# Rounding the feed-forward weights of a two-layer decoder: two of six chunks on GpSimd, later places on VectorE, zero fillers

**Trace summary.** How to read it: one execution, slowest core, us unless ns; L and a number is a source line. 1 busy time by engine, 2 the same in 40 slices (tenths; PEclk the granted TensorE clock), 3 DMA queues, 4 the chain that set the end, 5 groups by cost and what they waited for, 6 DMA issues and landing times.

```text
span 226.2 us, 4863 instructions; the slowest of 8 cores (224.0 to 226.2 us)
## 1 busy us (share of the span) xinstructions
PE 203.3 (90%) x1837; PEld 151.3 (67%) x1837; DVE 172.3 (76%) x388; ACT 121.1 (54%) x285; POOL 59.8 (26%) x88
## 2 busy tenths in 40 slices
PE   0289999999899897999999998898899999999993
PEld 0136778884367475888888886684455669888481
DVE  2789659888739699868898999974999985831464
ACT  2764376435494267888877775333284214364171
POOL 4114079001131304433453333333040010330100
PEclk9999999999999999999999999999999999999999
DMA  6998999940006308997999830000000000000001
GB/s 149 209 206 176 272 267 333 325 132 25 0 0 211 119 1 190 309 304 212 303 325 293 285 87 3 1 3 0 0 0 3 0 4 0 0 3 0 0 0 49
DMA packets 14392, 27.15 MB, mean 120 GB/s; under 512 B 2528, under 2 KB 7456, under 8 KB 13856
## 3 DMA queue, kind: packets, MB, share of 16 engines
q1 hardware_dynamic: 14080, 25.78, 40.2%
q10 hardware_dynamic: 288, 1.05, 1.5%
HBM read 26.56 MB, written 0.26 MB: 119 GB/s over the span
## 4 chain that ended last, share of the span: by engine, by line
PE 45%; DVE 32%; issue 8%; ACT 5%; DMA 4%; POOL 3%; SPq 1%; POOLq 0%; DVEq 0%; ACTq 0%
PE PS L602 11%; PE PS L628 6%; DVE wreg L1231 4%; DMA wreg<-l0w_dram 4%; PE PS L365 3%; PE PS L707 3%; PE PS L352 3%; PE PS L395 3%; PE PS L771 2%; PE PS L402 2%; DVE fw L1495 2%; DVE E L1222 2%; DVE st L1220 2%; DVE wreg L1493 2%; PE PS L388 2%
## 5 line engine op out<-in xcount | busy, mean ns | idle before, releaser
L602 PE MATMUL PS<-xT_hi,wreg 128*128 128x256 f16 x264 | 48.3, 273 | 0.0
L1178 POOL TENSOR_TENSOR hid<-hid 128x256 f16<-128x256 f32 x33 | 28.0, 850 | 50.0 <-ACT hid L795 50.0
L602 PE MATMUL PS<-xT_lo,wreg 128*128 128x256 f16 x132 | 36.0, 273 | 0.0
L365 PE MATMUL PS<-ones,ident_b 128*128 128x512 bf16 x113 | 34.0, 394 | 0.0
L1231 DVE SCALAR_TENSOR_TENSOR wreg<-stage,wreg 128x768 f16<-128x768 f32 x33 | 31.2, 949 | 0.2 <-ACT wreg L795 0.2
L628 PE MATMUL PS<-wreg,hid 128*128 128x256 f16 x198 | 28.4, 273 | 2.9 <-POOL hid L1178 2.0
L602 PEld LDWEIGHTS PS<-xT_hi,wreg 128*128 128x128 f16 x264 | 25.8, 98 | 3.1 <-issue 0.2
L795 ACT ACTIVATE wreg<-stage 128x768 f16<-128x768 f32 x33 | 27.2, 835 | 0.3 <-DMA stage<-experts_dram 0.3
L795 ACT ACTIVATE hid<-hid 128x256 f16<-128x256 f32 x37 | 15.4, 415 | 18.5 <-DVE hid L1518 17.4
L628 PEld LDWEIGHTS PS<-wreg,hid 128*128 128x128 f16 x198 | 17.8, 98 | 8.5 <-POOL hid L1178 4.7
L1513 DVE SCALAR_TENSOR_TENSOR hid<-PS,hid 128x256 f32<-128x256 f32 x33 | 13.8, 419 | 6.8 <-ACT hid L1003 6.7
(11 more groups left out here) (214 smaller groups left out, 392.4 us busy)
## 6 DMA issues: line engine op xcount, KB each, us to landing
stage<-experts_dram SPq DMA_DIRECT2D x33, 384.0 KB, 5.7
wreg<-ffn_w_dram SPq DMA_DIRECT2D x6, 384.0 KB, 6.3
wreg<-wq_dram SPq DMA_DIRECT2D x2, 1024.0 KB, 9.8
wreg<-woT_dram SPq DMA_DIRECT2D x2, 1024.0 KB, 15.7
wreg<-l0w_dram SPq DMA_DIRECT2D x4, 256.0 KB, 6.0
wreg<-wkcqT_dram SPq DMA_DIRECT2D x8, 128.0 KB, 4.6
kq<-picks_dram ACTq DMA_DIRECT2D x2, 512.0 KB, 5.7
wreg<-wqrT_dram SPq DMA_DIRECT2D x4, 192.0 KB, 6.3
```

What stands on the lines that cost most here:

```text
L365: pe.matmul(PS[:, bank, :].rearrange("p (a n) -> p a n", a=2), ident_b[:], rep(ones[:].bitcast(BF16), 2), start=True, stop=True)
L602: last = pe.matmul(ps_gu[s][:, TOK * h:TOK * h + TOK], w16[:, w + off:w + off + P], xT[:, c], start=(k == 0), stop=(k == 5))
L1178: pool.tensor_tensor(b_lo[p % 2], b_h[p % 2], b_hi[p % 2], ALU.subtract).then_inc(S.h_lo, 1)
```

**Old kernel.**

| | before |
|---|---|
| median of 3 runs | 228.73 us (228.43 to 228.75) |
| the profiled execution's own time | 228.0 us |
| its span, slowest core | 226.2 us (cores 224.0 to 226.2) |
| busy PE / DVE / ACT / POOL | 203.3 / 172.3 / 121.1 / 59.8 us |
| granted TensorE clock of the cores | 0.999 to 1.0 |
| chain that ended last | PE 45%, DVE 32%, issue 8% |

**Reference program.**

```python
def _L1_ffn_ref(x, gate_w, up_w, down_w, gate_scale, up_scale, down_scale):
    def _quantized_matmul(x, w, scale):
        wq = w.astype(jnp.float8_e4m3fn).astype(x.dtype)
        y = jnp.einsum('bsi,io->bso', x, wq)
        return y * scale
    gate = jax.nn.silu(_quantized_matmul(x, gate_w, gate_scale))
    up = _quantized_matmul(x, up_w, up_scale)
    return _quantized_matmul(gate * up, down_w, down_scale)
...
x = x + _L0_attn_ref(_layernorm(x, axis=-1), ...)
x = x + _L0_xattn_ref(_layernorm(x, axis=-1), ctx_512, ctx_512)
x = x + _L0_ffn_ref(_layernorm(x, axis=-1), ...)          # 64 experts and a shared one
x = x + _L1_attn_ref(_layernorm(x, axis=-1), ...)         # causal attention
x = x + _L1_xattn_ref(_layernorm(x, axis=-1), ctx_512, ...)  # latent attention
x = x + _L1_ffn_ref(_layernorm(x, axis=-1), ...)
```

**Change tried.** The rounding pieces are ordered and placed anew. VectorE rounds chunks 0 to 3 and computes the exponents of chunks 4 and 5; GpSimd does the other ten pieces of chunks 4 and 5, seven of them behind its `keys` of the causal attention and three behind the reciprocal square root of the latent attention's norm. VectorE's pieces are 10 in the expert loop (12 before), then up to 13, 16, 16, 18, 20, 22 of the list at the old places, and the last four at two new places, behind the latent softmax (`probs1`) and between the two tiles' statistics of the last norm (`add`). The fillers multiply a buffer of zeros.

```diff
-ROUNDING = [(what, c) for c in range(FCHUNKS) for what in ("exponent", "step")]
-ROUNDING += [(what, c) for c in range(FCHUNKS) for what in ("add", "subtract", "test", "guard")]
-ROUND = dict(xT=17, v=(21, 23), probs=27, y=30, q_xT=36)
+IN_FIRST = 2 * DC * FFN // WCOLS
+ROUNDING = [(what, c) for c in range(IN_FIRST) for what in ("exponent", "step")]
+ROUNDING += [("exponent", c) for c in range(IN_FIRST, FCHUNKS)]
+EXPERT_ROUNDING = len(ROUNDING)
+ROUNDING += [(what, c) for c in range(IN_FIRST) for what in ("add", "subtract", "test", "guard")]
+ROUND = dict(xT=13, v=(16, 16), probs=18, y=20, q_xT=22, probs1=24, add=26)
+ROUNDING_OUT = [(what, c) for c in range(IN_FIRST, FCHUNKS) for what in ("step", "add", "subtract", "test", "guard")]
+ROUND_OUT = dict(keys=7, query=10)
...
             def keep_warm(n, bank):
                 while n >= 2:
-                    pe.matmul(PS[:, bank, :].rearrange("p (a n) -> p a n", a=2), ident_b[:], rep(ones[:].bitcast(BF16), 2), start=True, stop=True)
+                    pe.matmul(PS[:, bank, :].rearrange("p (a n) -> p a n", a=2), zeros[:].bitcast(BF16)[:, 0:P], rep(zeros[:].bitcast(BF16), 2), start=True, stop=True)
...
                     pe.wait_ge((S.f_h_hi, S.f_h_lo)[k], m + 1)
+                    if (m, k) == (0, 0):
+                        pe.wait_ge(S.f_out_step, len(ROUNDING_OUT))
...
-            pe.wait_ge(S.f_ready, FCHUNKS)
+            pe.wait_ge(S.f_in_ready, IN_FIRST)
...
+            pool.memset(zeros[:], 0.0)
...
+            def round_out_to(n):
+                while rounded[0] < n:
+                    what, c = ROUNDING_OUT[rounded[0]]
+                    raw, step, test, w = ffn_raw[c], ffn_step[c], ffn_test[c], ffn_f16[c]
+                    if rounded[0]:
+                        pool.wait_ge(S.f_out_step, rounded[0])
+                    if what == "step":
+                        pool.wait_ge(S.f_exponent, c - IN_FIRST + 1)
+                        ins = pool.tensor_scalar(step, step, F8MIN, F8STEP, ALU.max, ALU.mult)
+                    if what == "add":
+                        ins = pool.tensor_tensor(raw, raw, step, ALU.add)
+                    if what == "subtract":
+                        ins = pool.tensor_tensor(w, raw, step, ALU.subtract)
+                    if what == "test":
+                        ins = pool.tensor_scalar(test, w, F8OVER, 0.0, ALU.mult, ALU.mult)
+                    if what == "guard":
+                        ins = pool.tensor_tensor(w, w, test, ALU.add)
+                    ins.then_inc(S.f_out_step, 1)
+                    rounded[0] += 1
+
             rsqrt(S.a_var, 2, S.a_rstd)
             for u in TILE:
                 pool.wait_ge(S.a_qkT, TILES + u + 1)
                 keys(u).then_inc(S.a_kbd, 1)
+            round_out_to(ROUND_OUT["keys"])
             rsqrt(S.x_var, 2, S.x_rstd)
+            round_out_to(ROUND_OUT["query"])
...
-                    round_to(min(p - FFN_PAIR, 2 * FCHUNKS))
+                    round_to(min(p - FFN_PAIR, EXPERT_ROUNDING))
...
             for h in range(2):
                 latent_probs(1, h)
+            round_to(ROUND["probs1"])
...
-            moments(o, S.m_var, 0, S.l_done, latent_add)
+            moments(o, S.m_var, 0, S.l_done, latent_add, lambda: round_to(ROUND["add"]))
```

**Predicted.** VectorE alone was taken to set the pace in the second layer's first attention. About 1.05 us passed on from the row maximum plus 0.25 at the residual add gave 1.3, less 0.3 charged: 1.0 us faster, 227.7 us, range 226.5 to 229.2.

**After the run.**

| | before | after |
|---|---|---|
| median | 228.58 us (228.26 to 228.75, 4 runs) | 233.50 us (232.47 to 233.87, 4 runs) |
| the profiled execution's own time | 228.0 us | 233.87 us |
| its span, slowest core | 226.2 us | 232.0 us |
| busy DVE / POOL | 172.3 / 59.8 us | 172.7 / 78.9 us |
| granted TensorE clock of the cores | 0.999 to 1.0 | 0.98 to 0.992 |

A forecast was written before the change was run, and what follows sets the result against it.

The forecast's parts named there:

- the charge for running GpSimd beside VectorE: Second layer's first attention: GpSimd beside VectorE slows VectorE; 0.3 us charged against the 1.3 us gain.
- Seven at 1.56 us: GpSimd's seven 128x768 pieces from 168.7 on, 1.56 us each, done near 179.8, about a microsecond before its reciprocal square root.
- The forecast's way to the slower side: GpSimd's seven pieces at 2.0 us each end near 182.9; the square root starts half a microsecond later; about 229.2 us.
- 1.25 us was to be had at the first row maximum: Moving rounding pieces from ahead of the first row maximum gives 1.25 us, not 2.46; TensorE passes on about 1.05.
- At the variance 1.3 us was forecast: Ahead of the reciprocal square root: variance ready near 181.1 instead of 182.4, 1.3 us earlier.
- the mechanism of the later places: Second layer's first attention: rounding pieces leave places where another engine is already ready; later ones go where VectorE waits.
- The zero fillers: TensorE's fillers multiplying zeros: given nothing in the forecast, the granted clock being at full speed in every slice.
- the granted clock at full speed in every slice: TensorE's clock taken as full in every slice, the reason for giving the zero fillers nothing.
- The late pieces behind the latent softmax and in the last norm: Latent stage and feed-forward behind it: they only shift, since the late pieces fall into waits.

**Why the prediction was wrong.**

**The main cause.** The kernel became 4.9 us slower (228.58 to 233.50) because GpSimd's rounding pieces ran beside the norm ahead of the latent attention, where nothing hides what VectorE and GpSimd lose, and held VectorE up there. The variance's last piece, two columns wide, took 1.16 us instead of 0.18, and the two normalizations 2.81 us instead of 0.74. TensorE, whose filler had run out, stood idle for 3.49 us, its granted clock fell to 0.50 (1.2 of 2.4 GHz), and its next products took 5.57 us instead of 3.67. With GpSimd's second chunk alone moved behind the normalization the kernel took 227.90 us and the clock stayed full; with only a longer filler over the idle time it took 231.86. So about 1.6 us of the loss is the clock, and the rest, about 3.3 us, is the norm: some 2.4 us of held-up normalization and 1.0 us of a late square root.

That 1.0 us has two causes that no run separates. VectorE's variance was ready only at 183.38, and GpSimd, whose program has the square root behind its add, was in that add until 183.34.

**The step that failed: the charge for running GpSimd beside VectorE.** The prediction took 0.3 us for it, from one slowed rounding piece (1.08 us against 0.37), and had no term for the norm's own pieces or for the clock. VectorE's four rounding pieces in that stretch took 5.72 us where the kernel without GpSimd's rounding shows 2.82, but waits for TensorE hid most of that: the variance began 0.6 us later for it (182.22 against 181.59). That alone was twice the charge. What was left out is larger: the norm's own pieces, which stand on the path, 1.0 us at the variance (with GpSimd's lateness) and 2.4 us in the normalization, and the clock behind them. The row that gave the warning was in the trace of before, where a test took three times as long while GpSimd's `keys` ran. It was read as a slowing of one piece. By its end (168.91, GpSimd's at 168.69) it looks like the others: a wait for the end of GpSimd's piece, whatever the length of VectorE's.

The Trainium skill, "SBUF — State Buffer", section "SBUF: two separate sides", says that GpSimd and certain VectorE operations share a port pair under an exclusive lock, held for a whole instruction, with the other side blocked. The trace agrees at the norm: VectorE's pieces ended 0.03, 0.15 and 0.15 us behind GpSimd's. It does not agree for one subtract of VectorE, which ended at 180.32 within GpSimd's step of 178.10 to 181.46, having taken 1.46 us instead of 0.96. With the second chunk moved back, a guard likewise took 1.06 us instead of 0.56 and ended at 184.86, within the step of 183.59 to 186.41.

**GpSimd's own pieces were mis-sized.** Seven at 1.56 us, scaled from a 1.04 us multiplication of 512 columns, were to end at 179.8 (168.7 and seven times 1.56 make 179.6); they ended at 183.34. The two-operand pieces took 1.8 us and the test 0.84, but the step, one operand in fp32, took 2.79 and, beside two of VectorE's rounding pieces, 3.36 us. The forecast's way to the slower side, a late square root, did come true: it began at 183.45 us, 1.0 us later than in the kernel before. It was priced at half a microsecond, 229.2 us in all, since nothing but that start was thought to move. The Trainium skill, "GPSIMD Engine Reference", section "Engine selection", says that GpSimd is about twice as slow as VectorE with two inputs and near line rate with one. The trace agrees for two (1.82 us against 0.95) and not for the fp32 step (2.79 against 0.55).

**The gain was mis-sized too.** 1.25 us was to be had at the first row maximum, from scores that were half done near 167.65. With all rounding on VectorE at the later places the maximum started at 168.23, when all 16 matmuls of the row that began at 167.10 had run, instead of 168.90: 0.67 us. At the variance 1.3 us was forecast and 0.6 came (181.59 against 182.18); that kernel took 227.88 us, ratio 0.9974 (0.9955 to 0.9992). So the mechanism of the later places was right, at about half its size, and in the kernel after GpSimd's hold-up ate that gain before the norm began (182.22 against 182.18).

**What held.** The zero fillers change nothing that shows: with the old ones put back the kernel took 233.94 us, ratio 1.0241 against 1.0229, and the intervals overlap. But "the granted clock at full speed in every slice" was a reading of the kernel before, and it did not outlast 3.49 us without a matmul. The Trainium skill, "TensorE: Matmul & The Clock Gate", section "What's actually happening", says that throttled is the resting state and activity lifts it; the trace agrees, 0.50 behind the idle stretch and 1.00 with a filler over it. The late pieces behind the latent softmax and in the last norm fell into waits, as forecast: the two kernels were 5.58 us apart before them and 5.7 at the end.

**What to carry to other kernels.**

Work given to GpSimd is not free for VectorE: look which VectorE pieces run in the same stretch, and keep GpSimd's long pieces away from short ones on the path, since each may wait until GpSimd's has ended, as the piece of two columns did here. Look also at what GpSimd itself has to do next behind its long pieces. Moving work into VectorE's waits gained as much here (227.88 us) as giving it to GpSimd, once GpSimd stood clear of the norm (227.90). After any shift, see whether TensorE's filler still covers its longest wait: here the lower clock behind a longer wait added about 1.6 us.

**What the runs showed of the hardware.**

- Beside GpSimd's pieces, VectorE's rounding pieces and the norm's variance and normalization, which read and write SBUF alone, were held up, even a piece of two columns (1.15 us instead of 0.17). The row maxima and subtractions from PSUM (0.68 and 0.69 us) and the residual add with one PSUM operand (0.41) took as long as without GpSimd; so did the norm's statistics (0.43), although they read and write SBUF alone.
- GpSimd's fp32 maximum-and-multiply on one 128x768 operand took 2.79 us, longer than its two-operand add of the same size (1.82) and three times its fp16 multiply (0.84). Why is not settled here.
- 3.49 us without a matmul were followed by a granted clock of 0.50; behind a wait of 0.53 us in the same place of the kernel before the clock stayed at 1.00.
